# Four column tiles of 32 tokens for the mixes and the gate of a fused block kernel

## The edit

The mixes and the product of the gate with the low-rank projections are issued as four matmuls of 32 tokens each, where the mixes had two of 64 and the gate one of 128. Each quarter goes to its own 32 columns of the array and its own 32 partitions of the output. The orders of steps of all five engines are replaced by others; the steps are the same.

```diff
+COLS = 4
...
 ORDER = {
     "PE": """
-        2G U G U G 2U 2V G 4U 2V G 3U G V 2U G V 3U V U V 2U G U V U V G 2U 2A V G 4A G 2U 2A V 4A 2U 2A V A G 3U V U V 3U V G 2U V G V U Y 2U G V 2S 2U M 2S
...
+        2G U G U G 4U V G V U V G 3U V G 2U V U G V 3U V U V 3U 2V U 2A G 2U 4A G V U 2A V 4A G A U 2A G 3U 2V 3U G V 3U V 2U 2V 2U G U 2S Y V 2M S G S M S 2U
...
                         for j in range(TILES):
                             h, jj = divmod(j, 2)
                             for c in range(DC):
-                                done = nc.tensor.matmul(G[:, j * GW:(j + 1) * GW], x32[:, h, c, jj * P:(jj + 1) * P], route_w[:, c],
-                                                        start=c == 0, stop=c == DC - 1)
+                                for q in range(COLS):
+                                    tile = slice(q * P // COLS, (q + 1) * P // COLS)
+                                    at = jj * P + q * P // COLS
+                                    done = nc.tensor.matmul(G[tile, j * GW:(j + 1) * GW], x32[:, h, c, at:at + P // COLS], route_w[:, c],
+                                                            start=c == 0, stop=c == DC - 1)
                         done.then_inc(g_gate, 1)
...
                         for i in range(QUAD):
                             h = QUAD * g + i
-                            for q in range(2):
-                                half = slice(q * P // 2, (q + 1) * P // 2)
-                                done = nc.tensor.matmul(M[half, h * HV:(h + 1) * HV],
-                                                        pt[:, u % 2, i * P + q * P // 2:i * P + (q + 1) * P // 2], vp[:, j, h],
+                            for q in range(COLS):
+                                tile = slice(q * P // COLS, (q + 1) * P // COLS)
+                                done = nc.tensor.matmul(M[tile, h * HV:(h + 1) * HV],
+                                                        pt[:, u % 2, i * P + q * P // COLS:i * P + (q + 1) * P // COLS], vp[:, j, h],
                                                         start=h == 0, stop=opens(b, j), skip_group_check=True)
                         done.then_inc(a_O, 1)
```

More of the change, by code:

```diff
@@ L76 @@
     "PE": """
-        2G U G U G 2U 2V G 4U 2V G 3U G V 2U G V 3U V U V 2U G U V U V G 2U 2A V G 4A G 2U 2A V 4A 2U 2A V A G 3U V U V 3U V G 2U V G V U Y 2U G V 2S 2U M 2S
-        M S V M S M S 3U M Y V M Y S V U M U Y 2M V 2S Y 3U M S Y V M S 3U V U V 3U V U M S V M Y M 2S 2U M Y V M Y S M Y U 2M A V Y A U Y 4A G 3U V G V 2A U
-        4A U 3A 2U V 2U V 2U V 4U 2V 2S Y V M 2S M S M S 2M S G M Y G M Y S U M G Y 2M 2S G Y 3U V M S Y V M S U M 3U V S V U M Y M S 2U Y U V M 2S M Y V 3M
-        2A U Y U A Y V 3A U G U G U V 2A U 4A U V 3A 4U V U V G U G 2U V U G U V 2S Y V G M 2S M 2U M V M 2S 2U Y U G M 2V G S M Y S G 4U G V M Y S V 2M S 3U
@@ L81 @@
[L81 to L88, removed]
@@ L89 @@
-        3U V U V 3U V U V 3U 2V""",
-    "DVE": """
[L91 to L102, removed]
@@ L103 @@
-    "ACT": """
[L104 to L109, removed]
+        2G U G U G 4U V G V U V G 3U V G 2U V U G V 3U V U V 3U 2V U 2A G 2U 4A G V U 2A V 4A G A U 2A G 3U 2V 3U G V 3U V 2U 2V 2U G U 2S Y V 2M S G S M S 2U
@@ new lines @@
+        G V M S 3U V S Y M V U Y 2M S 2U S V 2U Y 2M S V 2U S U V Y M V M S Y M 4U V S V U Y 2M S 3U Y V U M Y M 2S V Y 2A 3M 2U 2A Y V Y U 2A V 2A G 4A G U
+        2A U A 2U V 2U V 2U V 4U 2S Y V 2M 2S V 3M 2S V S Y 2M S Y 2G U G Y M S 2M 2S G M Y M S Y 2U V 2U M S Y V 2M S 3U V S V Y 2M S U M Y 2A 2M 2U 2A Y V Y
+        2U 4A G V 4A G 2U 3A V 2U V 3U V 2U V 2U V U Y U 2S V U M S M V M 2S G U M S G S U G Y M V M G Y S M S 3U V U V G Y 2M S 2U G S V Y M 2U G M V Y M G
+        2S 2U Y V 2M S 3U V Y V U Y 2M 2S Y U M U 2A 2M V 2A Y 2U Y V 4A 2U 4A G V 3A G 3U V U V 3U V U V 3U 2V Y 3U 2S U V 2M 2S U V 3M 2S U Y 2U 2M G V Y G
@@ new lines @@
+        2S 2U G V U V G 2U Y 2U V 3M 2S U V S U V M Y M G S U Y U V G 3M 2S Y 2U G U V U G U V U S V Y 2M S 2U 2A Y 3M V 2A Y 2U Y V 2A 2U 2A G V 4A G 2U 3A V
+        3U V U V 3U V U V 3U V Y V 2U 2S U M S M S U V 2M 2S U V 2U S U Y V G M Y M S U G U V G 2U V G U Y M S 2U V 2M S U 2V S U Y G 2M S Y 2U G M V Y G 2M
+        2S 3U G V Y 2U V U M Y M S V M Y S 2U 2A 2M V 2A Y 2U Y V 2A 2U 2A G V 4A G 2U 3A V 3U V U V 3U V U V 3U V Y V 2U 2S U M S M S U V 3M 2S U V 2U S Y M
+        U Y G V M S G U G U V G 2U V Y U M S 2M S V 2U S U V U V M Y U M S U V Y M G 2M Y 2S 3U V U S U V M Y V G M S M Y 2A G 2M U G 2U 2A Y V Y 2U 4A G V 4A
@@ new lines @@
+        G 2U 3A V 3U V U V 3U V 2U V U V Y 3U V U 2S V 2M 2S U M S M S 2U V U S U Y 2M S V Y V 4U M S V Y 2M S U V S U M Y M S Y V Y 3M 2S Y M S M S M 2A Y 2M
+        G Y 2A G Y U Y 4A G 4A G 3A 3U 2V G 3U G U V U V 2U Y V 3U V 2S V 2M 2S U 3M 2S 2U Y V U M S U Y M S V 3U V U Y U 3M 2S V S U M Y U M S Y V U V U Y M
+        S 2M S V S Y 2M S M Y 2M 2Y 2G 4U V G 2U G V U G V U G 2U V 2U V 2U V 2U V U V G 3U V G V U G 3U G 2V 4U V U V 3U V U V 3U V U V 3U V U V 3U 2V""",
+    "DVE": """
+        H 4G H G H G H G 5H 3G H 2R G 2H G 2H R G 4H R G H 2R A G R H G 2H R 3H R H 3G R A R A R G 3A R G 4A R G 4A R 4A G 4A G R G R 3G R D R 2D 2R A R A D G
+        A R 2P Y G P G R P 2D 2R P Y R D P Y P G Y G R D P R 2D Y R P R Y R D P Y P Y G 2R D P R 2D 2Y R D R P Y P D Y 2P G Y 2A Y R A Y A Y R 2G 2A R 3A G 5A
+        G R 2A R 4A 4R 3D 2R G R D 2R A 2P R Y R 2P 2D R P G Y G P Y G Y G D G D 2P 2D P Y G Y P 2G 2Y G R D P D R P 3D R Y P R Y P D R P Y P Y G 2A Y R A Y A
+        Y R 2G 5A G 5A G R 6A 5R D R D R D R D 3R A Y 2R G P G P G R P G D P D R G P Y D G P G Y R P 3G R G D R Y G P 2D Y G P R Y D G P R Y P G R D Y R P D G
+        D Y R Y R D P Y P D G Y G 2P Y R G 2A Y R A Y R A Y 2G 5A R 5A G 5A R A G 3R D R 3D 3R Y A 2R P R P R 2P D R 2G Y G D R P G P Y G 2R Y R G 2R G D R D
+        G R G 2P 2D 2R G P R G 2Y G P D Y D R G 2P D Y G D R D G 2R Y G R P Y P D 2G P Y P R Y 2A Y G A Y R A Y 2G R 2A R 3A G 5A G R 6A 4R D R 3D 2R Y R A 2R
+        2P R 2P R 2D G R G P G R Y G P Y 3R G Y R G R D G R D R P 2G P 2D Y 2R G R G P Y G P D Y D G P R Y P G 2D G R 2Y G 2R D R P Y P D Y P 3G Y P R 2A Y A
+        Y R A Y 2G R 2A R 3A G 5A G R 6A 4R D R 3D 2R Y R A 2R 2P R 2P R 2D 2G R G P Y R G P 2Y G 3R G R G R 2D R G R 2P 2D R P R G Y R G Y D P G D R P Y G P
+        D Y D R D Y P 2R Y R G P D P Y P G Y G 2A Y R 4G A Y A Y R 2G 5A G R 5A G R 6A 3R 2D 2R D R D Y R A R 2P 2R 2P R 2D R P R Y P 2R 2Y R G R D R D P R P
+        R 2D P Y R Y P R 2Y R D G D 2P 2D 2Y D 2P D 2P Y 2G Y 2A 2Y G 2A 2Y G 5A G 5A G A 2G A 3G 2R A G D R D R 2D G 2R Y 2R 4P D Y R D P 2R P R Y R Y G R D
+        R D R 2P 2D P Y 2R Y R P R Y R Y G D R D R 2P 2D R D Y P Y P D P Y P Y G 3Y 7G 2R G 2R G 2R 2G 3R 2G 6R 2G R G R G R G R G 2R G 13R""",
@@ new lines @@
+    "ACT": """
+        4G H 2G H 2G 11H G 2R H 4G 2H R 2G 3H G R G H R H R 6H G 4R G 4A 2G 2A R 3G 2Z 2A Z 3A Z 3A G R G 10A G 2R 3G R G R 2G 3R 4A 2G R G 2R Y 4R Y 4R Y 2A
+        R 3A Y 3A R 2A 3G A G A G 4A 3Z G Z R 4A 9R 3A R A R Y 9G Y 4R Y 2A R 3A Y 3A R 2A 2G A G A 2G 2A 2Z 2A 2Z G R 4A 9R A R 3A 2R 6G R 2G Y G 2R 6G R 2G
+        Y R G 3R Y R 5A Y R 5A G A G A R 2A 2G Z 2A 2Z G Z 4A G 7R 3A R A 3R Y 2R 8G 4R G 3R 3G Y 2G R 3G 2R G R Y R 5A Y R 5A R 4G A Z A G 2A 2Z 2A Z G R 4A
+        7R 4A 6R G Y 5G 2R 2G 2R G 3R 3G Y 3G R 2G 2R G Y 2R 5A Y R 5A R 4G A Z A G 2A 2Z 2A Z G R 4A 7R 4A 5R Y R 8G 3R G 4R Y R 6G 3R Y 2G 2A G R 3A Y 3A R
+        2A 2G A G A 2G 2A 2Z 2A 2Z G R 4A 7R 4A 5R Y 6R Y R Y 2A 6G 4A Y 2A 2G 8A G 4A 2R 4G 2Z G 2Z R G 6R Y 8R Y 3R 2Y 6G 2R G R 3G R 2G R G R G R G 7R 5G R
+        G R 2G 2R G 10R""",
@@ L110 @@
     "POOL": """
[L111 to L114, removed]
+        H 5G A G 4A 2G 3W 3A W Y 6W 2Y 4W 2Y 2W Y 2A 2G 2A 3R 3W 3A W 2R Y R Y 2W Y 2G 4W 2Y 5W Y W 2A 2G 2A R W R 2W R 3A W R Y R G W G W R W G W G 2W 2Y 4W
@@ L115 @@
+        2Y 2W Y 2A 2G 2A 4W 3A Y 2R W 2Y G W R G 2R 2W R 2W G 2Y W G 4W Y W 2A 2G 2A 4W 3A Y 2R 2W G R G 2R 2W R 2W 2Y G W G 3W 2Y 2W Y 2A 2G 2A 4W 3A Y 2R 2W
+        2Y G R G 2R 2W R 2W 2Y W G W G 3W Y W 2A 2G 2A 4W 3A Y R 2W 2R W R W R 2W 2Y R 4W 2Y 2W 2G Y 4A 2G 4W 2A 2Y W Y W 2R 2W R 2W 2Y 2R 2W R 3W Y W 3G R G
+        5R 2G""",
     "SP": """
-        H 2X 4A K E A E A 5E K 2E K 2E K 2E 2K 6E 3A K A E A E A 5E K 2E K 2E K 2E K E K 5E O 3A O K X A E A E A 5E K 2E 2K 4E 2K 6E 3A O K A E A E A 5E K O X
@@ L117 @@
-        3E K 2E K 2E 2K 5E 3A K A E A E A 5E K 2O 2E K X 2E K 2E 2K 6E 3A K A E A E A 5E K 2O 2E X E K E K 2E 2K 6E 3A K A E A E A 5E K O 3E K 2E K 2E 2K E O
-        4E 3A K A E A E A 5E K O 2E K 2E K 2E O 2K 6E 4O""",
+        H 2X 3A K A E A E A 5E K 3E 2K 4E 2K 5E 3A K A E A E A 5E K 2E 2K 4E 2K 6E O 3A K A E A E A 2E O 3E K X 3E 2K 4E 2K 5E 3A K A E A E A 5E K 2O E X E 2K
+        4E 2K 6E 3A K A E A E A 5E K 2O 2E X 2K 4E 2K 6E 3A K A E A E A 5E K 2O 2E X 2K 4E 2K 6E 3A K A E A E A 5E K O 2E O 2K 4E 2K 6E 3A K A E A E A 5E K O
@@ L119 @@
+        2E 2K 3E O E 2K 6E 4O""",
 }
```

## The computation

```python
def _L0_ffn_ref(...):                    # stages 1 and 3, on layernorm(x)
    logits = jnp.einsum('bsd,ed->bse', x, gate_W) + gate_b
    top1 = jnp.argmax(jax.nn.softmax(logits, axis=-1), axis=-1)
    base = jnp.einsum('bsd,fd->bsf', x, wi_W) + wi_b
    for i in range(lora_A.shape[0]):
        lora = jnp.einsum('bsr,fr->bsf', jnp.einsum('bsd,rd->bsr', x, lora_A[i]), lora_B[i])
        expert_out = jnp.einsum('bsf,df->bsd', jax.nn.relu(base + lora), wo_W) + wo_b
        out = out + (top1 == i).astype(x.dtype)[..., None] * expert_out

def step(carry, inp):                    # stage 2, per token; 16 heads of 16
    C = ft * C + it * (vt[..., :, None] * kt[..., None, :])
    n = ft * n + it * kt
    ht = jnp.einsum('bhde,bhe->bhd', C, qt)
    denom = jnp.maximum(jnp.abs(jnp.einsum('bhd,bhd->bh', n, qt)), 1.0)[..., None]
    ...
# then y @ wo, rmsnorm, silu(h2 @ w_gate) * (h2 @ w_up) @ w_down

x = x + 0.5 * _L0_ffn_ref(_layernorm(x), ...)
x = x + _L0_attn_ref(_layernorm(x), ...)
x = x + 0.5 * _L0_ffn_ref(_layernorm(x), ...)
```

## Baseline

| | |
|---|---|
| time, median of 3 runs | 1018.99 us (1018.2 to 1022.51) |
| the profiled execution: time, and its span | 1017.38 us, 1015.6 us |
| TensorE matmuls busy | 959.7 us, 94% of the span, 9224 records |
| TensorE weight loads busy | 916.8 us, 90% |
| VectorE busy | 701.4 us, 69% |
| ScalarE busy | 353.2 us, 35% |
| GpSimd busy | 315.4 us, 31% |
| chain that ended last, by engine | PE 75%, DVE 7%, issue 6%, SPq 4%, DMA 4%, ACT 2% |
| of the chain: the mixes (L1203), the gate (L1104) | 6%, 3% |
| mean granted TensorE clock | 0.983 |

### Profiler output for the unedited kernel

How to read it: one execution, slowest core, us unless ns; L and a number is a source line. 1 busy time by engine, 2 the same in 40 slices (tenths; PEclk the granted TensorE clock), 3 DMA queues, 4 the chain that set the end, 5 groups by cost and what they waited for, 6 DMA issues and landing times.

```text
span 1015.6 us, 23878 instructions
## 1 busy us (share of the span) xinstructions
PE 959.7 (94%) x9224; PEld 916.8 (90%) x9224; DVE 701.4 (69%) x1452; ACT 353.2 (35%) x700; POOL 315.4 (31%) x333
## 2 busy tenths in 40 slices
PE   4999999999989999999999999999989988987998
PEld 4999999988889999999999999999989978986998
DVE  5866867777679775798558955688567765774432
ACT  5664214331443225331523243233521162114231
POOL 1122213361335222551334421442332442323200
PEclk9999999979999999999999999999999999996999
DMA  7107421642064306440355105621455035500000
GB/s 272 64 7 168 129 67 31 166 115 84 26 174 110 86 22 162 120 118 23 91 146 148 39 18 145 158 70 33 100 143 143 16 87 137 155 23 1 2 11 32
DMA packets 125782, 92.39 MB, mean 91 GB/s; under 512 B 57540, under 2 KB 106244, under 8 KB 125670
## 3 DMA queue, kind: packets, MB, share of 16 engines
q1 hardware_dynamic: 125670, 90.86, 33.7%
HBM read 73.53 MB, written 17.30 MB: 89 GB/s over the span
## 4 chain that ended last, share of the span: by engine, by line
PE 75%; DVE 7%; issue 6%; SPq 4%; DMA 4%; ACT 2%; POOL 1%; ACTq 0%; DVEq 0%; POOLq 0%
PE bank L992 19%; PE bank L994 17%; PE bank L993 17%; PE bank L1203 6%; DMA dm<-f_scratch 3%; PE bank L1183 3%; PE bank L1104 3%; PE bank L1027 2%; PE bank L1093 2%; SPq L388 1%; SPq L416 1%; PE bank L1217 1%; DVE dm L927 1%; PE bank L1232 1%; SPq L421 1%
## 5 line engine op out<-in xcount | busy, mean ns | idle before, releaser
L927 DVE TENSOR_TENSOR_SCAN dm<-dm,ident 128x512 f32<-128x512 f32 x128 | 165.4, 1304 | 12.9 <-DMA dm<-f_scratch 12.9
L992 PE MATMUL bank<-wo_hi,r_h 128*128 128x256 f32 x512 | 152.0, 297 | 12.1 <-DVE r_l L767 9.9
L582 ACT ACTIVATE r_h<-bank 128x512 fp32r<-128x512 f32 x128 | 76.6, 599 | 235.9 <-PE bank L1027 235.5
L992 PE MATMUL bank<-xT_hi,wi_hi 128*128 128x256 f32 x512 | 147.5, 288 | 0.2 <-DVE wi_lo L753 0.2
L994 PE MATMUL bank<-wo_lo,r_h 128*128 128x256 f32 x512 | 145.3, 284 | 0.0
L993 PE MATMUL bank<-wo_hi,r_l 128*128 128x256 f32 x512 | 145.3, 284 | 0.0
L994 PE MATMUL bank<-xT_lo,wi_hi 128*128 128x256 f32 x512 | 144.9, 283 | 0.0
L993 PE MATMUL bank<-xT_hi,wi_lo 128*128 128x256 f32 x512 | 144.9, 283 | 0.0
L522 POOL TENSOR_TENSOR wv<-vp,dm 128x68 f32<-128x68 f32 x128 | 54.9, 432 | 268.1 <-DVE dm L927 152.0
L767 DVE SCALAR_TENSOR_TENSOR r_l<-bank,r_h 128x512 fp32r<-128x512 f32 x128 | 87.2, 684 | 70.6 <-ACT r_h L582 70.2
L992 PE MATMUL bank<-xT_hi,wgu_hi 128*118 128x256 f32 (+1 forms) x384 | 112.8, 294 | 5.4 <-DVE gm L776 5.2
(11 more groups left out here) (158 smaller groups left out, 2242.5 us busy)
## 6 DMA issues: line engine op xcount, KB each, us to landing
dm<-f_scratch SPq DMA_DIRECT2D x128, 256.0 KB, 3.7
arena<-parts_scratch SPq DMA_DIRECT2D x72, 128.0 KB, 3.4
arena<-parts_scratch SPq DMA_DIRECT2D x24, 256.0 KB, 4.7
x<-in_x SPq DMA_DIRECT2D x16, 256.0 KB, 3.8
parts_scratch<-pa SPq DMA_DIRECT2D x32, 128.0 KB
parts_scratch<-pb SPq DMA_DIRECT2D x32, 128.0 KB
parts_scratch<-pc SPq DMA_DIRECT2D x32, 128.0 KB
cumE<-c_scratch SPq DMA_DIRECT2D x16, 256.0 KB
```

The lines of the kernel that those rows point to most:

```text
L582: nc.scalar.activation(r_h[:, n].rearrange("p a t -> p (a t)"), U[use % 2][:], ACT.Relu).then_inc(f_rh, 1)
L927: v.tensor_tensor_scan(dm[:, g], dm[:, g], ident4[:], 0.0, ALU.mult, ALU.add).then_inc(a_D, 1)
L992: nc.tensor.matmul(dst, lh, rh, start=first, stop=False, **more)
```

## Measured

Change in run time: -2.8%.

| | before | after |
|---|---|---|
| time, median (lowest to highest) | 1020.75 us (1018.2 to 1027.71) | 992.42 us (990.85 to 995.43) |
| ratio to before, 95% interval | | 0.9716 [0.966, 0.9771] |
| profiled execution: span | 1015.6 us | 989.1 us |
| TensorE busy / not busy in the span | 959.7 / 55.9 us | 918.4 / 70.7 us |
| mean granted TensorE clock | 0.983 | 0.969 |

The medians are of four runs each. The kernel became 28 us faster. The groups of TensorE after the change, in the columns of the earlier trace rows, are these.

A forecast was written before the change was run, and what follows sets the result against it. It took TensorE, busy 94% of the span, as the bound. Mixes 26 us less and gates 18 less make 44, counted as 38 after waits: 981 us, 968 to 1021 in 8 of 10 cases.

The forecast's parts named there:

- Both products are bound by the weight load: Mixes and gate on TensorE: record spacing follows stationary columns, 107 ns for 128, 58 for 64, about 33 for 32.
- Tiles load at once: Mixes on TensorE: both array halves get weights at once, two starts within 10 ns; so four tiles would load together.
- The prices, 0.27 us a mix and 0.58 us a gate: TensorE: mix 0.27 us for 0.47, 26 us less over 128; gate 0.58 for 1.71, 18 us less over 16.
- The rival, that 29 ns is already the pace of a load with its matmul: Mixes on TensorE: doubled records make a mix 0.93 us, adding 59 us, gates 2; 1080 us; slower given 0.19.
- The milder rival: TensorE: two records of one tile hold up the next; mixes even, only the gate saves, near 1008 us; no separate chance.
- Some of that turns into waits: Whole kernel: under the new order part of the 44 us saved becomes waits for VectorE and DMA, so 38 count.

## Afterwards

### Why the prediction held, and where its size was off

**The cause.** The kernel became 28 us faster (1020.8 to 992.4 us, ratio 0.9716 [0.966, 0.9771]) because TensorE, busy for 94% of the span, needs 46.1 us less for two groups of small products: 55.6 us for 83.4 in the mixes and 13.6 for 31.9 in the gates. With the four tiles alone, in the old order of steps, the kernel took 998.9 us and in a second series 996.3 us, so the tiles carry 21 to 25 of the 28 us. With the new order alone it took 1041.3 us, so the order is no gain by itself.

**Both products are bound by the weight load: right.** The prediction read this from 107 ns per record with 128 stationary columns and 29 ns with two tiles of 64, though only 40 and 17 columns move. After the change a record starts each 9.5 and 8.9 ns. With the mix's records issued tile by tile, the first records of a mix, all of one tile, started about 30 ns apart after a first gap of about 50, where the prediction had 33 ns for a load of 32 columns. For the gate with four tiles the runs do not tell whether the load or the 40 moving columns set the 38 ns of a round of four.

**Tiles load at once: right, and shown.** The prediction took two starts within 10 ns, on different halves of the array, as the sign. With the same records issued tile by tile, so that neighbours share a tile, they started each 23 ns on average for 8.9, the mixes were busy for 111.4 us for 55.6, and the kernel took 1041.4 us in the one run made. The Trainium skill, "TensorE: Matmul & The Clock Gate", section "Part 3: Packing small matmuls — row/col tiling", describes matmuls on different tiles of the array that run concurrently, with about 4 ns between starts. The traces agree in kind. Here each matmul also brings a weight load, and the spacing is 8.9 ns: four records start close together, and the next four about 30 ns after them.

**The prices, 0.27 us a mix and 0.58 us a gate: right within 6%.** Measured were 0.28 and 0.61 us, and 46.1 us together where the sum had 44. The mix was priced by a straight line through 107 ns a record for 128 stationary columns and 58 ns for 64, which gives 33 ns a round; it took 36 ns on average. The gate was priced by its moving columns, as 40 of the 136 that take 120 ns, which gives 36 ns a round; it took 38.

**The rival, that 29 ns is already the pace of a load with its matmul: wrong.** It gave 1080 us. The Trainium skill, "TensorEngine Tiling (Array Packing)", section "Instruction Overhead", gives each matmul on this chip about 60 cycles of overhead, which at 2.4 GHz is an estimated 25 ns. The 8.9 ns of four tiles in turn are below that, and the measurement decides: the figure does not bound neighbours on different tiles. The milder rival, that two records of one tile hold up the next tile so that mixes stay even, would have left the mixes near 83 us and falls as well. The prediction put it near 1008 us, which its own figures do not give: 18 us of the gates less than 1019 is 1001.

**"Some of that turns into waits": right in kind, too small.** This is the term that was mis-sized. The prediction gave back 6 of 44 us and said 981; measured were 19.6 of 46.1 us in the profiled executions. TensorE's time without work rose from 55.9 to 70.7 us, by 14.8, and its other groups were busy for 4.8 us more. TensorE was without work for 69.3 us with the new order and the old long steps, for 69.1 us with the new order and only the mixes shortened, and for 70.7 us with everything. So in the new order the idle time hardly depends on the length of the steps. With the long steps that order took 21 us more than the old one. That does not make the order the reason why the whole change gained only 28 us, for in the old order the shorter steps raised the idle time themselves, from 55.9 to 77.4 us in an execution 6 us slower than that kernel's median, and gained 21 to 25 us. Either order gives back about 20 of some 45 us. The waits in the changed kernel are for VectorE and GpSimd: the selected projections `u_rep` (5.4 us for 0.2 before), the weighted values `wv` (6.1 us, not listed before), the weighted scores `pt` at the score step (4.6 us for 0.9). Of these `u_rep` (4.9 us) and `pt` (4.9 us) grew with the tiles alone too, while `wv` (0.8 us there) is the new order's: with it and the long steps it is 4.3 us.

**Both terms by themselves.** Inside the new order a saving shows almost whole. Shorter mixes brought the kernel from 1041.3 to 1010.1 us, 31 us for 28 of busy time, and shorter gates from 1010.1 to 992.4 us, 18 us for 19. From the kernel before, the 21 us that the order costs with the long steps come off these 49, and 28 are left. The two terms do not simply add: the order costs 21 us with the long steps and gives 0 to 7 us with the short ones. The prediction treated order and tiles as one and had no term for the order.

**The clock.** The mean granted clock of the profiled executions fell from 0.983 to 0.969. Worked out as 2 x (1 - clock) x span, the time at the lower of the two levels, 1.2 GHz for 2.4, rose from 34.5 to 61.3 us. The execution profiled before had the highest clock of that kernel's executions, half of which lie below 0.976 and none above 0.983, so the usual difference is smaller. One stretch places a part of it: from 740 to 850 us the clock was 0.91 in the changed kernel and 0.92 in the new order with the long steps, but 0.99 before and 0.98 with the tiles alone in the old order.

```profile
740.00:850.00 110.00, 97.91 (x1355) 0.91 0.41 111
740.00:850.00 110.00, 100.14 (x960) 0.92 0.40 102
740.00:850.00 110.00, 100.33 (x996) 0.99 0.41 104
740.00:850.00 110.00, 100.46 (x1330) 0.98 0.38 97
```

The new order has a wait of 4.2 us for `wv` there, with long and with short steps; with the tiles alone the longest such wait is 0.6 us. In the changed kernel the clock fell while TensorE was without work in that wait: it was 1.00 from 774 to 775 us and 0.50 from 776 to 777. In the new order with the long steps it fell in the same wait. Under the lower clock the large products start each 0.21 us, and at full clock each 0.12. The first lines are from a stretch at 0.57, the last two from one at full clock:

```profile
214.00:227.50 13.50, 8.78 (x124) 0.57 0.60 159
...
219.57 0.21 PE bank L992
219.78 0.21 PE bank L993
...
514.77 0.28 PE L991 MATMUL bank<-xT_hi,wgu_hi 128*118 128x256 f32 x1
514.89 0.28 PE L992 MATMUL bank<-xT_hi,wgu_lo 128*118 128x256 f32 x1
```

Up to about half of the added 26.8 us is thus slower work, which agrees with the 4.8 us by which the other groups grew and leaves room for a part in the waits. No experiment held the clock fixed, so how much of the 19.6 us is the clock's is open. So is what the new order adds to the tiles: 0 to 7 us by the two series.

### What to carry to other kernels

Where a product has few moving columns, look at the spacing of its records, not at their length: if it follows the stationary columns, the weight load binds, and narrow column tiles issued in turn load side by side. Issue neighbours to different tiles; the same instructions tile by tile lose the gain. Price a redrawn order of steps as a term of its own, and time it both with the old steps and with the new: here it cost 21 us with the long ones and nothing with the short ones. And do not count on a saving at 94% busy to show whole: of some 45 us of TensorE's work saved, 21 to 28 showed.

### What the runs showed of the hardware

Four column tiles of 32, each record with a weight load of its own, keep a pace of one record each 8.9 ns (17 moving columns) and 9.5 ns (40 moving columns), so 23 more moving columns cost 0.6 ns a record. In a mix four records start about every 30 ns. With the matmuls of a mix issued tile by tile, single records started about 30 ns apart, after a first gap of about 50, while one tile was at work, and 23 ns apart on average over the mix. A line through 107 ns for 128 columns and 58 ns for 64 gives 33 ns.
